# A recurrent block with attention and two expert layers: input halves first on two queues, GpSimd's clearing ahead of the first moments, zero matmuls ahead of the first transposes

### What does this kernel compute?

```python
x = L0_attn_x                      # 8 sequences x 512 tokens x 128, one sequence for each core
xn = _layernorm(x, axis=-1)        # no gain, no bias
s = state_space_block(xn)          # in_proj, causal conv of 4 taps, gate, scan with decay 0.9, out_proj
g = _silu(attention_and_moe(xn))   # 16 heads of 8, softmax; layernorms; 8 experts, one chosen for each token
x = x + s * g
xn = _layernorm(x, axis=-1)
s = linear_attention(xn)           # 4 heads of 32
g = _silu(moe(xn))                 # 15 experts, 3 chosen for each token, and a shared one
return x + s * g
```

### Which lines change?

The second half of the input is now the first transfer that ScalarE's queue issues, in parallel with the first half on SyncE's; the weights `w_k` go to SyncE's queue, in second place, and `ident` is second on ScalarE's. GpSimd clears `pad`, `v_aug` and `up` before it waits for the first moments; `bv_wide` stays behind the two 1/sqrt steps. TensorE issues eight matmuls of the cleared `pad` with itself (128 columns of weights, 256 columns streamed, into a bank that is not in use yet) as soon as `pad` is clear, and one more after the transposes of each half. Their result is never read.

```diff
+WARM = [8, 1, 1]
...
-CONSTS = ["mhalf", "bv_wide", "pad", "up", "v_zero", "v_ones", "decay", "ebase", "lg", "m8v", "lv"]
+CONSTS = ["pad", "mhalf", "v_zero", "v_ones", "up", "bv_wide", "decay", "ebase", "lg", "m8v", "lv"]
...
             sp.dma_start(half(x_all, 0), half(xr, 0)).then_inc(x_in[0], 16)
-            sp.dma_start(half(x_all, 1), half(xr, 1)).then_inc(x_in[1], 16)
+            sp.dma_start(w_k[:], d["w_k"]).then_inc(w_stack, 16)
             sp.dma_start(vec[:], d["vec"]).then_inc(w_vec, 16)
...
+            def warm():
+
+                pe.matmul(ps_c[:, 0:SH], pad[:, 0, :], flat(pad), start=True, stop=True)
...
+            pe.wait_ge(consts.sem, consts.after("pad"))
+            for i in range(WARM[0]):
+                warm()
             pe.wait_ge(w_ident, 16)
             for h in range(H):
                 pe.wait_ge(pre[h].sem, pre[h].after("xn"))
                 pe.wait_ge(ga.read, ga.start(f"xT_{h}"))
                 turn(ps_a, flat(half(xn, h)), TH).then_inc(ga.made, 1)
+                for i in range(WARM[h + 1]):
+                    warm()
             pe.wait_ge(w_stack, 16 * 2)
...
+            act.dma_start(half(x_all, 1), half(d["x"].rearrange("b (t p) d -> b p t d", p=P)[0], 1)).then_inc(x_in[1], 16)
             act.dma_start(ident[:], d["ident"]).then_inc(w_ident, 16)
-            act.dma_start(w_k[:], d["w_k"]).then_inc(w_stack, 16)
             act.dma_start(w_q[:], d["w_q"]).then_inc(w_stack, 16)
...
+            p.memset(pad[:], 0.0).then_inc(consts.sem, 1)
             p.memset(mhalf[:], -0.5).then_inc(consts.sem, 1)
+            p.memset(v_aug[:], 0.0).then_inc(consts.sem, 1)
+            pool.wait_ge(consts.sem, consts.after("v_zero"))
+            p.memset(v_aug[:, :, :, HD:HD + 1], 1.0).then_inc(consts.sem, 1)
+            p.memset(up[:, :, 0:3], 0.0).then_inc(consts.sem, 1)
             pool.wait_ge(consts.sem, consts.after("mhalf"))
             for h in range(H):
                 rsqrt(0, TH * h, TH, pre[h], ["moments", "eps"])
             pool.wait_ge(w_vec, 16)
             p.tensor_copy(bv_wide[:], col("bv").broadcast_to([P, P])).then_inc(consts.sem, 1)
-            p.memset(pad[:], 0.0).then_inc(consts.sem, 1)
-            p.memset(up[:, :, 0:3], 0.0).then_inc(consts.sem, 1)
-            p.memset(v_aug[:], 0.0).then_inc(consts.sem, 1)
-            pool.wait_ge(consts.sem, consts.after("v_zero"))
-            p.memset(v_aug[:, :, :, HD:HD + 1], 1.0).then_inc(consts.sem, 1)
```

### What did one profiled run look like?

How to read it: one execution, slowest core, us unless ns; L and a number is a source line. 1 busy time by engine, 2 the same in 40 slices (tenths; PEclk the granted TensorE clock), 3 DMA queues, 4 the chain that set the end, 5 groups by cost and what they waited for, 6 DMA issues and landing times.

```text
span 197.6 us, 3400 instructions; the slowest of 8 cores (193.7 to 197.6 us)
## 1 busy us (share of the span) xinstructions
PE 167.9 (85%) x1100; PEld 119.7 (61%) x1100; DVE 138.4 (70%) x398; ACT 97.1 (49%) x203; POOL 66.2 (33%) x85
## 2 busy tenths in 40 slices
PE   0179798798989898998899789799977999999981
PEld 0034233354545444555476678689967999899970
DVE  1613669968668668885613487884789879997884
ACT  2025345676555645666787674454742342334420
POOL 1610046999967676263400033110011280000000
PEclk9999958999999999999999999999999999999996
DMA  6999970000000000000000000000000000000000
GB/s 118 287 301 302 336 263 2 0 0 5 3 0 3 0 0 0 3 0 0 0 3 2 0 3 2 0 0 0 3 0 2 3 0 0 3 27 2 5 0 27
DMA packets 4175, 8.42 MB, mean 43 GB/s; under 512 B 807, under 2 KB 3006, under 8 KB 3774
## 3 DMA queue, kind: packets, MB, share of 16 engines
q1 hardware_dynamic: 3726, 7.62, 12.5%
q10 hardware_dynamic: 432, 0.59, 1.4%
HBM read 7.94 MB, written 0.26 MB: 42 GB/s over the span
## 4 chain that ended last, share of the span: by engine, by line
PE 68%; DVE 12%; issue 6%; POOL 5%; ACT 4%; DMA 2%; SPq 0%; DVEq 0%; POOLq 0%; ACTq 0%
PE bank L459 8%; PE bank L471 8%; PE bank L673 6%; PE bank L561 6%; PE bank L548 6%; PE bank L441 6%; PE bank L424 5%; PE bank L418 4%; PE bank L660 3%; PE bank L658 3%; PE bank L659 3%; DMA x_all<-in_x 2%; POOL uc L1331 2%; DVE acc L1187 2%; DVE nm L935 1%
## 5 line engine op out<-in xcount | busy, mean ns | idle before, releaser
L935 DVE TENSOR_REDUCE nm<-bank 128x1 f32<-128x512 f32 x64 | 42.7, 685 | 17.8 <-PE bank L441 17.8
L754 ACT ACTIVATE probs<-bank 128x512 f32<-128x512 f32 x64 | 37.1, 599 | 26.8 <-PE bank L459 26.5
L459 PE MATMUL bank<-qx,ks 128*128 128x512 f32 x64 | 32.4, 511 | 1.2 <-ACT probs L754 0.8
L845 ACT ACTIVATE gel<-bank,vec 128x256 f32<-128x256 f32 x34 | 16.0, 474 | 27.9 <-PE bank L660 27.1
L441 PE MATMUL bank<-ks,qm 128*128 128x512 f32 x56 | 24.5, 440 | 1.4 <-DVE nm L935 1.3
L1270 POOL TENSOR_SCALAR rstd<-mv 128x2 f32<-128x2 f32 x8 | 1.8, 225 | 55.7 <-DVE mv L917 55.7
L673 PE MATMUL bank<-fc,a 128*128 128x128 f32 x120 | 18.9, 280 | 1.6 <-DVE acc L1187 1.6
L1317 POOL TENSOR_TENSOR qx<-qs,vec 128x512 fp32r<-128x512 f32 x16 | 17.1, 1092 | 8.4 <-DVE qs L942 8.4
L459 PEld LDWEIGHTS bank<-qx,ks 128*128 128x128 f32 x64 | 12.0, 188 | 11.5 <-issue 9.7
L1169 DVE SCALAR_TENSOR_TENSOR a<-bank,vec,gel 128x256 f32<-128x256 f32 x34 | 16.3, 480 | 3.7 <-PE bank L660 1.6
L1187 DVE SCALAR_TENSOR_TENSOR acc<-bank,comb,acc 128x128 f32<-128x128 f32 x60 | 18.0, 342 | 0.3 <-PE bank L673 0.2
(11 more groups left out here) (206 smaller groups left out, 322.4 us busy)
## 6 DMA issues: line engine op xcount, KB each, us to landing
w<-in_w SPq DMA_DIRECT2D x2, 1024.0 KB, 10.7
fc<-in_fc SPq DMA_DIRECT2D x1, 1920.0 KB, 16.4
fc<-in_fc SPq DMA_DIRECT2D x1, 960.0 KB, 18.1
rows<-in_rows SPq DMA_DIRECT2D x1, 512.0 KB
x_all<-in_x SPq DMA_DIRECT2D x2, 128.0 KB, 3.9
w_k<-in_w_k ACTq DMA_DIRECT2D x1, 256.0 KB, 4.8
w_q<-in_w_q ACTq DMA_DIRECT2D x1, 256.0 KB, 6.2
w_dt<-in_w_dt SPq DMA_DIRECT2D x1, 256.0 KB, 5.1
```

Source lines behind the costliest of these rows:

```text
L459: pe.matmul(ps_t[j % 2][:], ks[:, g, kt * P:(kt + 1) * P], qx[:, n % 2, 2 * rp:2 * rp + 2, :], start=True, stop=True).then_inc(t_made, 1)
L754: a.activation(probs[:, j % ITEMS, :], ps_t[j % 2][:], ACT.Exp, scale=SCALE).then_inc(exp_done, 1)
L845: a.activation(gel[:, k % RING, :], ps_g[k % RING][:, 0:SH], ACT.Gelu, bias=bias).then_inc(gelu_done, 1)
L935: v.tensor_reduce(nm[:, n % 2, t, r:r + 1], ps_m[i % 2][:], AX, ALU.max, negate=True).then_inc(s_read, 1)
```

### How fast was the old version?

| what | value |
|---|---|
| median time of 3 runs | 199.85 us (199.82 to 200.44) |
| profiled execution: its time, span of the slowest core | 199.35 us, 197.6 us |
| spans of the eight cores | 193.8, 196.6, 194.1, 194.6, 194.5, 197.6, 196.6, 193.7 us |
| busy share PE, DVE, ACT, POOL | 85%, 70%, 49%, 33% |
| chain that ended last: PE, DVE, issue, POOL, ACT, DMA | 68%, 12%, 6%, 5%, 4%, 2% |
| input halves, 128 KB each: issue to landing, median | 3.9 us |

### What was predicted before the run?

Until the first keys at 11.76 us a serial head was taken to bound the kernel. Gains of 3.3 and 2.4 us, 5.7 in sum, less 0.4 for the zero matmuls: 199.85 - 5.3 = 194.6 us, range 192.6 to 197.8.

### Did it help?

Run time went down by 2.5%.

The changed kernel takes 194.99 us (median of 4 runs, 193.78 to 195.70); the kernel before took 199.88 us beside it. The ratio is 0.9751, 95% interval 0.9708 to 0.9794: faster by 2.5%, about 5 us. The profiled execution took 195.70 us, the longest of the four, its slowest core 193.9 us.

What follows compares the result with a forecast made beforehand.

Steps and rivals of the forecast that it cites:

- what the zero matmuls hold back: Ahead of the transposes on TensorE: the zero matmuls standing in front were to cost 0.4 us, taken off the gain.
- a second fall of the granted clock: Clock falls to 0.5 at 24.7 to 29.6 us and may fall again; about 2.5 us, counted only in the slower case.
- Input and clearing: Head, up to the last normalising: both halves at about 4 us save some 1.5 us, earlier clearing 1.8 us.
- Keys "from 11.76 to about 8.5 us": Start of the first keys: 3.3 us earlier, not much lower because w_q lands at 7.9 us.
- Products at the fast rate: Keys, queries and first u on TensorE: zero matmuls raise the rate beforehand, about 0.8 us each, 2.4 us together.
- The rest is chained behind them: After the first maxima: the remaining work follows in a chain, so the 5.7 us gained before them carries through.
- Eight zero matmuls at the slow rate throughout: Slower case: they take 6.8 us, transposes at 8, keys at 11; with another clock fall 201.8 us; slower had chance 0.08.

### Why was the prediction right?

The prediction was 194.6 us; measured are 194.99. **The main cause is a shorter head, the serial work up to the first maxima: between the slowest cores these come 4.8 us earlier, at 14.06 instead of 18.87 us.** It has two parts. The second half of the input comes 2 us earlier, which alone (the transfers moved and nothing else) made the kernel 1.44% faster, 196.95 us. And TensorE is at its fast rate when the keys come: with the ten zero matmuls taken out of the changed kernel it took 197.4 us, 2.4 more. The mechanism was forecast. One term, what the zero matmuls hold back, was mis-sized, and one loss, a second fall of the granted clock, was left out of the sum. Point by point:

- **Input and clearing: both halves at about 4 us, 1.5 us less, and the normalising 1.8 us less.** Right. On the slowest cores the second moments start at 4.11 instead of 6.16 us, and the normalising takes 0.60 instead of 2.39; it ends 3.4 us earlier, against the 3.3 that were forecast. With the clearing moved alone the kernel took 198.27 us instead of 200.15: that overlap was worth 1.8 us on the slowest core. In the changed kernel, though, the early clearing isn't what earns it. With the transfers moved and the clearing left late, the normalising (6.31 to 6.91 us) was over before the clearing began (9.32 us), and adding the early clearing changed nothing measurable (ratios 0.9856 and 0.9863). I had given each part its own share; the second is contained in the first. The Trainium skill, "SBUF — State Buffer", section "Who interferes with whom", says of VectorE in one of its two-port modes that the engine that asks second waits for the other's whole instruction. The trace of the kernel before agrees on the ends, the normalising ending at 10.46 us and the clearing of `v_aug` at 10.31. By the starts it doesn't show which asked second: the first of the two normalising instructions started at 8.07, 0.44 us ahead of that clearing, and took 2.32 us itself. In which mode VectorE was, no run here shows either.
- **Keys "from 11.76 to about 8.5 us".** This term was mis-sized: 9.56 us on the slowest core, 8.2 to 9.8 over the eight. The gain is 2.2 us and not 3.3, or 2.9 with the 0.4 us taken off for the zero matmuls. On the slowest core it was mostly the zero matmuls: they run until 7.7 us, 1.6 us after the first half is normalised. From the last normalising to the keys it took 2.53 us there, on the slowest core of the kernel without zero matmuls 1.68, and in the kernel before 1.30. So the zero matmuls cost 0.85 us where I had taken 0.4, and another 0.4 is there without them too, probably since both halves are now transposed one right behind the other. On two other cores (3 and 5) it was `w_q`, which came later than I assumed: it landed 5.8 to 8.0 us after its issue. `ident`, now second in its queue, took 3.5 to 5.4 us instead of 2.5 to 3.4; with the zero matmuls it held back hardly anything, and without them the first transposes waited for it on four cores.
- **Products at the fast rate, "2.4 together".** Right: from the keys to the first maxima it is 4.50 instead of 7.11 us, 2.6 less (keys 0.90, queries 0.84, state-space input 0.88). The 0.8 us for each didn't follow from the rows behind it, 1.77 and 1.13 us, whose difference is 0.64; the first is from start to start and the second a duration. Without the zero matmuls, with all else changed, this stretch took 6.0 to 7.5 us. Part of what the zero matmuls hold back they return by faster transposes (0.38 instead of 0.66 us): between the slowest cores with and without them 0.85 us are lost ahead of the keys, and 2.9 won behind them (4.50 against 7.35). Here the granted clock reads 1.00 from the start in both kernels, and only the durations show the slow rate. The Trainium skill, "TensorE: Matmul & The Clock Gate", section "Part 1: The HAM clock gate (the "warmup" mystery)", says that the gated state is the default and activity lifts it. The durations agree with that (keys 1.84 us with little work before them, 0.94 with the zero matmuls), and the clock's row doesn't show it.
- **"The rest is chained behind them".** Only in part, and I didn't take off for it. Between the slowest cores of the two profiled executions the head won 5.13 us up to the first scores, and only 3.65 were left at the end. From the first scores to the end of VectorE's last instruction it took 158.8 to 159.5 us on all cores of the kernel before, and of the one without zero matmuls. In the changed kernel it took 159.3 to 159.5 on three cores, and 160.8 to 161.1 on the five whose granted clock fell a second time, between 33 and 38 or between 106 and 110 us. I named such a fall as a risk at 2.5 us; it costs about 1.5. Between the first maxima and the first scores another 0.3 us were won, for which I have no cause. That the number came out within 0.4 us is in part luck: the forecast gain of 5.3 us meets 4.9 between the medians, but only 3.65 between the profiled executions, and the profiled one of the changed kernel was the slowest of four that differ by 1.9 us (193.78 to 195.70).
- **Eight zero matmuls at the slow rate throughout, and 201.8 us.** The first half of it happened: the eight took 6.74 us on the slowest core, near the 6.8 (half of 1.77 us would have made it 7.1), and the transposes came at 7.67 us, near the 8. But from there the keys came at 9.56 us and not at 11, since the transposes and the products were at the fast rate by then. The second falls came too, and cost less than the 2.5 us.

What stays open is why the second fall comes. It was seen only with zero matmuls: the kernels without them, the one before among them, had none between 32 and 185 us in the profiled executions. The mean clock of a core never was below 0.973 in their runs counted here, and went down to 0.959 with them. Just ahead of it TensorE had stood 1.58 us for GpSimd (cores 3, 5 and 6) or 1.19 us for ScalarE's copy (cores 0 and 4). The kernel before stands 1.39 and 1.19 us at these two places, with no fall. Nor does the length of the pause decide: with five zero matmuls instead of eight, one core stood 1.56 us for GpSimd at the first place, also with no second fall. Whether the matmuls cause it or the shifted times of the pauses do wasn't tried.

### What carries over to other kernels?

Parts of a change to the head of a kernel need not add: moving the input alone brought 1.44% and moving the clearing alone 0.91%, but both together 1.37%, since one move can make another one's gain its own. With the zero matmuls the three parts alone sum to 3.0% and the whole is 2.5%, which the intervals don't tell apart; the traces show that the fast rate bought by zero matmuls can be lost where a late input makes TensorE pause, as on one core at a pause of 1.91 us. Look at all cores: here three of eight had the 2.39 us normalising in the profile of the kernel before, where the clearing began before it was over, and the slowest core sets the time. And look for what comes next: after the input it was the zero matmuls themselves on the slowest core, and the landing of `w_q` on two others.

### What was unexpected of the hardware?

- Whether two engines get in each other's way can hang on a landing time. In the kernel before, the normalising took 2.39 us on the cores where the clearing of `v_aug` began 0.44 us after its start (8.51 against 8.07), and 0.60 us on core 0, where the clearing came 1.27 us after it (8.87 against 7.60), late by the landing of `vec`, for which GpSimd waited there.
- The granted clock fell to its lower level at a pause of 1.91 us on core 0 of the kernel with zero matmuls alone, and stayed at 1.00 through one just as long (also 1.91 us, ahead of 11.42 us) on core 7 of the same execution. So the length of a pause by itself didn't decide.
- A second fall of the clock cost about 1.5 us (1.3 to 1.8 between the cores with and without it), at 33 us as well as at 106 us, and its presence differs from core to core in one execution.
